# Fifteen placements moved from the sync queue to ScalarE, and the last group's division on all partitions

**Trace summary.** How to read it: one execution, slowest core, us unless ns; L and a number is a source line. 1 busy time by engine, 2 the same in 40 slices (tenths; PEclk the granted TensorE clock), 3 DMA queues, 4 the chain that set the end, 5 groups by cost and what they waited for, 6 DMA issues and landing times.

```text
span 262.7 us, 6804 instructions; the slowest of 8 cores (259.4 to 262.7 us)
## 1 busy us (share of the span) xinstructions
PE 236.3 (90%) x2080; PEld 143.2 (55%) x2080; DVE 204.4 (78%) x388; ACT 166.6 (63%) x213; POOL 80.5 (31%) x83
## 2 busy tenths in 40 slices
PE   5899997899999999969879899979999989999883
PEld 5665574565655555545665555645646455655441
DVE  4677778578779899896869899899779989885034
ACT  2543338576777676476638667568767677378960
POOL 8280595585239970141200100052231000000100
PEclk9999999999999999997999999999999999999999
DMA  6683079100665800000012000000021000010101
GB/s 188 189 249 86 1 173 269 43 13 12 193 132 112 178 20 4 12 4 5 28 46 82 22 4 21 2 12 9 31 79 56 5 13 21 2 52 14 38 7 40
DMA packets 11113, 16.21 MB, mean 62 GB/s; under 512 B 4280, under 2 KB 7608, under 8 KB 11080
## 3 DMA queue, kind: packets, MB, share of 16 engines
q1 hardware_dynamic: 10012, 13.09, 19.0%
q0 software_dynamic: 624, 1.64, 2.0%
q10 hardware_dynamic: 444, 1.06, 1.2%
HBM read 4.79 MB, written 0.52 MB: 20 GB/s over the span
## 4 chain that ended last, share of the span: by engine, by line
PE 65%; DVE 9%; issue 9%; DMA 9%; ACT 5%; POOL 1%; ACTq 0%; DVEq 0%; POOLq 0%; SPq 0%
PE ring L674 21%; PE po L804 20%; PE ps L781 10%; DVE negmax L1045 6%; PE ps L626 4%; DMA q_stack<-q_split_next 3%; DMA late<-w_qkv 3%; PE ring L646 3%; PE ring L634 3%; ACT probs L976 2%; DMA q_stack<-q_split 1%; PE ps L706 1%; PE ring L651 1%; PE ring L682 1%; DVE dens L1126 1%
## 5 line engine op out<-in xcount | busy, mean ns | idle before, releaser
L1045 DVE TENSOR_REDUCE negmax<-ring 128x1 f32<-128x512 f32 x256 | 162.3, 684 | 22.9 <-PE ring L674 21.6
L976 ACT ACTIVATE probs<-ps 128x1024 f32<-128x1024 f32 x128 | 128.1, 1023 | 47.3 <-PE ps L781 46.6
L674 PE MATMUL ring<-k_stack,q_stack 64*128 64x512 f32 x256 | 94.5, 464 | 10.7 <-DVE negmax L1045 4.6
L781 PE MATMUL ps<-q_stack,k_stack 64*128 64x256 f32 x512 | 81.2, 305 | 2.5 <-ACT probs L976 1.8
L674 PEld LDWEIGHTS ring<-k_stack,q_stack 64*128 64x128 f32 x256 | 41.8, 184 | 56.3 <-issue 54.4
L781 PEld LDWEIGHTS ps<-q_stack,k_stack 64*128 64x128 f32 x512 | 56.7, 185 | 9.8 <-issue 8.4
L804 PE MATMUL po<-probs,vx 128*32 128x256 f32 x768 | 55.4, 391 | 0.9 <-ACT o_raw L942 0.8
L804 PEld LDWEIGHTS po<-probs,vx 128*32 128x32 f32 x768 | 18.8, 109 | 17.1 <-issue 6.0
L1325 POOL TENSOR_TENSOR attn<-attn,dens 128x256 f32<-128x256 f32 x5 | 3.7, 734 | 65.0 <-DMA dens<-dinv 65.0
L804 PE MATMUL po<-probs,k_split 128*32 128x256 f32 x256 | 18.6, 388 | 0.0
L1259 POOL TENSOR_TENSOR rstd<-var,mhalf 128x2 f32<-128x2 f32 x4 | 2.9, 714 | 42.8 <-DVE var L1005 42.8
(11 more groups left out here) (123 smaller groups left out, 216.0 us busy)
## 6 DMA issues: line engine op xcount, KB each, us to landing
k_stack<-k_split SPq DMA_DIRECT2D x12, 256.0 KB, 4.1
k_stack<-k_split_next SPq DMA_DIRECT2D x9, 256.0 KB, 4.7
q_stack<-q_split SPq DMA_DIRECT2D x9, 128.0 KB, 2.7
attn<-o_raw SPq DMA_DIRECT2D x15, 64.0 KB, 2.0
q_stack<-q_split_next POOLq DMA_DIRECT2D x3, 256.0 KB, 6.9
q_stack<-q_split POOLq DMA_DIRECT2D x6, 128.0 KB, 2.3
dens<-dinv SPq DMA_DIRECT2D x20, 32.0 KB
probs<-ctxT SPq DMA_DIRECT2D x1, 512.0 KB, 5.1
```

The lines of the kernel that those rows point to most:

```text
L674: mm = nc.tensor.matmul(dst, q_stack[lane, 2 * g + j, at:at + P], k_stack[l][lane, 2 * g + j, BANK * kh:BANK * kh + BANK], start=True, sto ...
L781: mm = nc.tensor.matmul(ps[:, s % 2, i, HQ * j:HQ * j + HQ], k_stack[l][lane, 2 * g + j, P * kb:P * kb + P], q_stack[lane, 2 * g + j, HQ * ...
L976: nc.scalar.activation(probs[:, s % PROBS, :], ps[:, s % 2].rearrange("p i n -> p (i n)"), ACT.Exp, scale=SCALE).then_inc(probs_ready, 1)
L1045: nc.vector.tensor_reduce(negmax[:, G % 2, kh, col:col + 1], src, AX.X, ALU.max, negate=True).then_inc(vector_emptied, 1)
```

**Timings so far.**

| what | value |
|---|---|
| time, median of 3 runs | 265.34 us (265.01 to 267.54) |
| the profiled execution: its time, its span | 264.43 us, 262.7 us |
| spans of the 8 cores | 259.4 to 262.7 us |
| busy: TensorE, VectorE, ScalarE, GpSimd | 236.3, 204.4, 166.6, 80.5 us |
| chain that ended last, by engine | TensorE 65%, VectorE 9%, issue 9%, DMA 9%, ScalarE 5% |
| exponentials: 128 of 1,023 ns each, idle of ScalarE before them | 128.1 us, 47.3 us |

**Reference program.**

```
def attention(x_q, ctx, Wq, bq, Wk, bk, Wv, bv):          # per head
    scores = (x_q @ Wq.T + bq) @ (ctx @ Wk.T + bk).T / 4
    return softmax(scores) @ (ctx @ Wv.T + bv)
x1 = layernorm0(x + attention0(x, ctx) @ W_o.T + b_o)
out = x1 + attention1(layernorm1(x1), ctx) @ bit_quant(Wo).T + bo
```

**Change tried.** For groups 1 to 15 the DMA that puts the maxima into `q_stack` is issued by ScalarE, straight behind its copy to `nm_t`, and not by the sync engine at a fixed place of its own program (group 0 was issued by ScalarE before too). After the last step, one of the four products of the last projection stands between the last two `values` calls and one behind the moves. The numerators and denominators of the last group are moved so that its two query blocks lie on the lower and the upper 64 partitions; one reciprocal and one product of 128x128 replace two of each of 64x128. The c = 1 product of each query block is split in two of 64 rows. The second ones need a copy of 64 rows of `wo` on other partitions, which a DMA brings at step 14 of the last unit.

```diff
@@ sync
-                if s % KB == KB - PLACE_MAX and s < STEPS - KB:
-                    place_max(sp, s // KB + 1)
...
                 if s == KB * NG * 3 + OUT_STEP:
+                    sp.wait_ge(w_quantized, O + 1)
+                    wait_emptied(sp, ("xnT", 1))
+                    sp.dma_start(wo_low, wo[P // 2:P, NL - 1, NC - 1, :]).then_inc(wo_copied, 16)
@@ tensor
+            def last_heads(dst, first):
+                for qb in range(QB):
+                    mm = nc.tensor.matmul(dst[last_rows[qb], :], eye[:, first:P:2],
+                                          o_raw[:, (GROUPS - 1) % 2, P * qb:P * qb + P], start=True, stop=True)
+                return mm
+
+            def last_part(bank, qb):
+                pe.wait_ge(attn_ready[UNITS - 1, NC - 1], qb + 1)
+                nc.tensor.matmul(bank[:, 0:D], attn[0:P // 2, NC - 1, P * qb:P * qb + P], wo[0:P // 2, NL - 1, NC - 1, :],
+                                 start=False, stop=False).then_inc(parts_made, 1)
...
-            for bank, item in zip(banks, outs):
-                for c in range(NC - 1):
-                    project_out(bank, item, c)
-            for of in range(VALUES_AFTER[STEPS - 1].stop, STEPS):
+            for of in range(VALUES_AFTER[STEPS - 1].stop, STEPS - 1):
                 values(of)
+            for bank, item in list(zip(banks, outs))[:PARTS_AHEAD]:
+                project_out(bank, item, 0)
+            values(STEPS - 1)
             fill(("dens",))
-            nc.tensor.matmul(last_values, eye[:, 0:P:2], o_raw[:, (GROUPS - 1) % 2, :], start=True, stop=True
-                             ).then_inc(last_moved, 1)
-            for bank, item in zip(banks, outs):
-                project_out(bank, item, NC - 1).then_inc(ring_full, 1)
+            last_heads(last_values, 0).then_inc(last_moved, 1)
+            for bank, item in list(zip(banks, outs))[PARTS_AHEAD:]:
+                project_out(bank, item, 0)
+            for qb in range(QB):
+                last_part(banks[qb], qb)
+            pe.wait_ge(wo_copied, 16)
+            pe.wait_ge(parts_made, QB)
+            pe.wait_ge(attn_ready[UNITS - 1, NC - 1], QB + 1)
+            for qb, bank in enumerate(banks):
+                right = wo[last_rows[0], NL - 1, NC - 1, :] if qb == 0 else wo_low
+                nc.tensor.matmul(bank[:, 0:D], last_attn[last_rows[qb], :], right, start=False, stop=True
+                                 ).then_inc(ring_full, 1)
@@ scalar, at the end of each step
                     if for_scalar(item):
                         empty(item)
+                    if item[0] == "maxT":
+                        place_max(act, item[1])
@@ vector, divide_last
-                for qb in range(QB):
-                    nc.vector.reciprocal(dens[rows, c, qs], bank_of(("dens",))[rows, qs]).then_inc(last_inverted, 1)
...
+                nc.vector.reciprocal(last_inverse, bank_of(("dens",))[:, 0:P]).then_inc(last_inverted, 1)
+                dve.wait_ge(last_moved, 1)
+                dve.wait_ge(last_inverted, 1)
+                nc.vector.tensor_tensor(last_attn, last_values, last_inverse, ALU.mult
+                                        ).then_inc(attn_ready[UNITS - 1, NC - 1], 1)
```

More of the change, by code:

```diff
@@ L107 @@
 OUT_STEP = 14
+PARTS_AHEAD = 1
 AFTER_TILES = {('xnT', 0), ('o', 1, 1), ('k', 1, 0, 1), ('o', 2, 1), ('k', 1, 1, 0), ('xnT', 1), ('o', 2, 0), ('o', 0, 1), ('q1', 1), ('bo', 0)}
@@ L309, in build_program @@
         ln0 = bcast_rows[:, NL:2 * NL, :]
-        last_values = ps[P - GH * DH:P, 0, 0, 0:HQ]
+        last_values = ps[:, 0, 0, 0:P]
+        last_inverse, last_attn = (zeros[:, P * n:P * n + P] for n in range(2))
+        last_rows = [slice(P // QB * (QB - 1 - qb), P // QB * (QB - qb)) for qb in range(QB)]
+        wo_low = rows[0:P // 2, 0, :]
         raw_ctx = probs[:, 0:KH, :].rearrange("p k (c n) -> p k c n", c=NC)
@@ L372, in build_program @@
         last_moved = sem("last_moved")
+        wo_copied = sem("wo_copied")
+        parts_made = sem("parts_made")
         last_inverted = sem("last_inverted")
@@ L745, in fill @@
                     pe.wait_ge(o_copied, GROUPS)
-                    mm = nc.tensor.matmul(dst[P - GH * DH:P, 0:HQ], eye[:, 1:P:2], o_raw[:, (GROUPS - 1) % 2, :],
-                                          start=True, stop=True)
+                    mm = last_heads(dst[:, 0:P], 1)
                 elif kind == "o":
@@ L1120, in divide_last @@
             def divide_last():
-                rows, c = slice(P - GH * DH, P), NC - 1
                 dve.wait_ge(ring_full, NUMBER["dens",] + 1)
-                for qb in range(QB):
-                    qs = slice(P * qb, P * qb + P)
-                    nc.vector.reciprocal(dens[rows, c, qs], bank_of(("dens",))[rows, qs]).then_inc(last_inverted, 1)
[L1127 to L1130, removed]
+                dve.wait_ge(max_cleared[NL], 16)
+                nc.vector.reciprocal(last_inverse, bank_of(("dens",))[:, 0:P]).then_inc(last_inverted, 1)
[3 more added lines that the diff above has]
+                                        ).then_inc(attn_ready[UNITS - 1, NC - 1], 1)
             def low_part(item):
```

**Forecast.** TensorE was taken to set the pace in the middle, with ScalarE waiting for scores. End -0.7 us, placement waits -0.3 and ScalarE's time +0.9 summed to about nothing: 265.2 us, range 263.2 to 267.8 us.

**Outcome.** New time over old: 1.0058, so slower.

| | before | after |
|---|---|---|
| time, median of 20 runs | 264.82 us | 266.53 us |
| ratio of after to before, 95% interval | | 1.0058 (1.0040 to 1.0076) |
| profiled execution: time, span | 264.43, 262.7 us | 265.47, 263.7 us |
| spans of the 8 cores | 259.4 to 262.7 us | 260.1 to 263.7 us |

Forecast was "about nothing".

The account below looks back on a forecast made before the run.

Parts of the forecast that it names:

- Issuing them from ScalarE can therefore give back half a microsecond at most: Fifteen placements in the middle: one kept TensorE waiting, for 0.5 us; gain from the move counted as 0.3 us.
- the stated range: Whole kernel: time expected between 263.2 and 267.8 us.
- ScalarE term: Placement issues between ScalarE's copy and next exponential: about 0.3 us each, not everywhere; six times 0.15, 0.9 us lost.
- the 1.1 us that was feared: Slow case: each issue holds ScalarE 1.1 us, about 0.6 us reaches TensorE at ten of fifteen placements, giving 270 us.
- the slack of 0.28 us: Every-step groups: exponential at 178.35 ended at 179.37; the product said to need it began at 179.65, 0.28 us later.
- the six groups at which a loss was expected: Groups with values taken at every step: little slack behind the exponential, estimated loss six times 0.15 us.
- nothing is lost: Groups with values taken in pairs at every second step: the exponential has about a step of slack, no loss.
- The end: After the last step: TensorE's three projections behind the moves outlast the division; last product near 258.6, not 259.31, 0.7 us saved.

**Why the prediction was wrong.**

**The main cause was not among its terms.** The placement in the sync engine's program was not only an issue: it began with a wait for ScalarE's copy, and everything behind it in that program waited too. Moving it away set those transfers free. The residual (512 KB) and the keys (three transfers of 256 KB) went out ahead of the placement of group 2, and the queries of heads 8 to 15 twice ahead of those of heads 0 to 7, which TensorE needs first. On cores at full clock this cost 0.55, 0.45 and 0.34 us. With the sync engine held at just these three places, for a landing at the first and for copies at the others, and ScalarE still issuing every placement, the kernel took 0.9964 (0.9941 to 0.9988) of the time before, against 1.0058 and, measured again, 1.0036 for the change. The cost follows the order: the placement of group 2 landed 1.7 us behind its issue with the large transfers behind it, 3.0 us with the keys 1.4 us ahead, and 3.7 to 4.9 us with residual and keys starting along with it, in a kernel whose sync engine waited there for the copy instead of the landing (1.0073 of the time before). TensorE had other work for 2.6 us after the issue, so a landing after 1.7 us cost nothing, and the others cost what lay beyond that. The Trainium skill says in "DMA: Bandwidth & Descriptors", section "Issuing engines are not separate DMA queues", that DMAs of the scalar, sync and GpSimd queues run on the same 16 DMA engines and interleave. The trace agrees: another issuing queue did not keep the placement clear of 1.25 MB on the sync queue (landed after 4.9 us, against 1.7 us).

**The failing step** was "Issuing them from ScalarE can therefore give back half a microsecond at most", counted as 0.3, with ScalarE's time as the only cost of the move. It asked only who waits for a placement, and put what waits behind one in the sync engine's program at nothing, without a reason; on cores at full clock that was worth 1.3 us of loss. Even the gain was smaller: the one wait for a placement, 0.54 us at group 15, vanished, but TensorE then waited 0.52 us for an exponential that the issue had pushed back, and 0.07 us was left. That the time still lay inside the stated range says little for the account: ScalarE's cost was put 0.7 us too high, and by luck this hid half of the missing term.

**The ScalarE term (0.9 us lost) was too large and put at the wrong place.** The length of an issue was right, 545 ns and not the 1.1 us that was feared. But the slack of 0.28 us was read from the wrong pair: the prediction took the product with the values that began 0.28 us after an exponential ended for the one that needs it, and it takes the results of the step before. The exponential itself was needed 3.3 us after its end. After the change that exponential came 0.77 us later and TensorE lost nothing. Of the six groups at which a loss was expected, those whose values are taken at every step, one stalled, by 0.34 us, and that was the queries' transfers, since it vanished in all three kernels whose sync engine was held ahead of them. ScalarE's issue did cost 0.22 us at group 9, where values are taken in pairs and where "nothing is lost" was the forecast: two score steps stand close together there, and the second waited 0.50 us for an exponential that began late. The three waits, at group 15 before and after and at group 9 after:

```profile
244.56 0.91 PE L781 MATMUL ps<-q_stack,k_stack 64*128 64x256 f32 x8 [0.54 <-DMA q_stack<-nm_t]
```

```profile
246.48 0.50 PE L800 MATMUL ps<-q_stack,k_stack 64*128 64x256 f32 x4 [0.52 <-ACT probs L1002]
```

```profile
163.43 0.51 PE L800 MATMUL ps<-q_stack,k_stack 64*128 64x256 f32 x3 [0.50 <-ACT probs L1002]
```

**The end was right in mechanism, and a little larger.** Forecast was 0.7 us saved with TensorE's own products setting the end; measured were 0.8 us from the last scores to the end on cores at full clock, and TensorE did wait for its own products. With the new end alone the kernel took 0.9952 (0.9930 to 0.9974) of the time before, 1.3 us less, and the mean span of its eight cores was 1.2 us less. For what goes beyond 0.8 us the forecast had no term: on three of the eight cores of the kernel before the clock fell to 1.2 GHz in the old end, which took 0.5 us longer there; it did so on no core in the seven profiles with the new end.

**What the sum leaves.** The stalls, ScalarE and the end sum to 0.7 us of loss on cores at full clock; 1.5 us and, a second time, 1.0 us were measured. It is not only that the slowest of eight cores sets the time, for in the second measurement the mean span of all eight grew too, from 261.5 to 262.9 us. The granted clock, averaged over cores and executions, was 0.987 and 0.986 in the two measurements of the change; it was 0.990 with the sync engine held at the three places, 0.991 with the new end alone, and with the placements alone it fell from 0.986 to 0.982. So a lower clock came with the changed order. No run separates what it cost from the stalls, but the wait for the copy of group 7 alone gave back 1.1 us of the mean span, where the stall was 0.45 us.

**What to carry to other kernels.**

An issue that waits in an engine's program also holds back everything behind it; before moving it, list what comes next in that program, when its data are ready, and whose transfers it will run beside. A small transfer that TensorE waits for should be ahead of the large ones: here it was so when it stood before them in the same program, or when they waited for its landing. Putting it on another queue did not do that, nor did releasing both on the same event. Slack is read between a producer and the consumer of that very step, so check which step's result an instruction takes before calling a gap slack.
